# A causal mask carried partly on the free rows of a score product

**Profiler page.** The page is one execution under the profiler, slowest core; times in us unless marked ns, Lnnn a source line. Parts: engine busy times, 40 slices in busy tenths (PEclk is TensorE's granted clock), DMA queues, the critical chain, the costliest instruction groups (busy, mean ns, idle before and its releaser), DMA issues.

```text
span 644.6 us, 21271 instructions
## 1 busy us (share of the span) xinstructions
PE 596.4 (93%) x7312; PEld 425.7 (66%) x7312; DVE 567.4 (88%) x1821; ACT 542.3 (84%) x1043; POOL 455.8 (71%) x522
## 2 busy tenths in 40 slices
PE   2468999999999999999999999999999999999774
PEld 1125677777767777777767777777777777777552
DVE  5787999899989999899989999899989999889732
ACT  3338899889998899889998899889998899889871
POOL 4004698758877598668877598768877598768882
PEclk9769999999999999999999999999999999999998
DMA  9442333444334343433344343434344343433100
GB/s 263 103 98 51 89 80 87 96 100 100 78 91 100 82 100 87 100 95 95 83 96 100 81 100 86 100 79 105 84 100 101 76 101 92 100 92 92 36 1 17
DMA packets 67595, 58.27 MB, mean 90 GB/s; under 512 B 8608, under 2 KB 67104, under 8 KB 67488
## 3 DMA queue, kind: packets, MB, share of 16 engines
q1 hardware_dynamic: 67488, 56.91, 36.8%
HBM read 4.32 MB, written 2.10 MB: 10 GB/s over the span
## 4 chain that ended last, share of the span: by engine, by line
PE 66%; POOL 10%; issue 8%; ACT 8%; SPq 3%; DVE 3%; DMA 0%; POOLq 0%; ACTq 0%; DVEq 0%
PE job L721 22%; PE score L721 19%; PE y L721 13%; PE approx L721 8%; POOL p_lo L398 5%; PE job L756 3%; POOL fg L413 3%; ACT fr L492 2%; ACT p_hi L483 2%; POOL ft L410 2%; ACT p L476 2%; SPq L293 2%; SPq L309 1%; DVE approx L628 1%; PE approx L796 1%
## 5 line engine op out<-in xcount | busy, mean ns | idle before, releaser
L398 POOL TENSOR_TENSOR p_lo<-p,p_hi 128x512 f16<-128x512 f32 x256 | 305.8, 1199 | 123.5 <-ACT p_hi L483 122.8
L628 DVE CUSTOM_DVE_ANT_0 approx<-approx,maskb 128x512 f32<-128x512 f32 (+3 forms) x512 | 242.6, 506 | 21.3 <-PE approx L721 20.9
L476 ACT ACTIVATE p<-score 128x512 f32<-128x512 f32 x320 | 195.2, 610 | 47.9 <-PE score L721 46.2
L721 PE MATMUL score<-stack 128*128 128x512 f16 (+7 forms) x1024 | 221.4, 300 | 0.5 <-ACT p L476 0.4
L483 ACT ACTIVATE p_hi<-p 128x512 f16<-128x512 f32 x320 | 206.0, 644 | 1.7
L721 PE MATMUL y<-v_hi,p_hi 128*128 128x65 f16 x1280 | 149.3, 194 | 9.4 <-POOL p_lo L398 6.9
L721 PE MATMUL y<-v_lo,p_hi 128*128 128x64 f16 x1280 | 149.6, 193 | 0.0
L721 PE MATMUL y<-v_hi,p_lo 128*128 128x65 f16 x1280 | 149.5, 193 | 0.0
L721 PEld LDWEIGHTS y<-v_hi,p_hi 128*128 128x128 f16 x1280 | 120.4, 97 | 30.9 <-POOL p_lo L398 13.0
L721 PE MATMUL approx<-stack 128*128 128x512 f16 (+3 forms) x512 | 122.9, 303 | 9.3 <-DMA stack<-qk 5.5
L721 PEld LDWEIGHTS y<-v_lo,p_hi 128*128 128x128 f16 x1280 | 118.5, 98 | 8.6
(11 more groups left out here) (78 smaller groups left out, 945.0 us busy)
## 6 DMA issues: line engine op xcount, KB each, us to landing
stack<-qk SPq DMA_DIRECT2D x384, 128.0 KB, 2.4
xs<-x_dram SPq DMA_DIRECT2D x8, 256.0 KB, 5.5
out_dram<-res SPq DMA_DIRECT2D x8, 256.0 KB, 2.6
stack<-mrow SPq DMA_DIRECT2D x64, 2.0 KB
w_raw<-wqT_dram SPq DMA_DIRECT2D x1, 512.0 KB, 4.0
w_raw<-wkT_dram SPq DMA_DIRECT2D x1, 512.0 KB, 6.5
w_raw<-wvT_dram SPq DMA_DIRECT2D x1, 512.0 KB, 6.9
w_raw<-wo_dram SPq DMA_DIRECT2D x1, 512.0 KB, 8.7
```

The costliest lines, as they stand in the source:

```text
L398: pool.tensor_tensor(p_lo[:, p % 2, s], p32[:, p % 2, s], p_hi[:, p % 2, s], ALU.subtract).then_inc(p_lo_pool, 1)
L476: nc.scalar.activation(p32[:, p % 2, c * 512:(c + 1) * 512], score_bank[(CH * p + c) % 2][:, :], ACT.Exp, scale=SCALE).then_inc(exp_done, 1)
L628: last = V.tensor_tensor_reduce(src[:, at:at + w], src[:, at:at + w], maskb[:, T - w:T], 1.0, LOWEST, ALU.add, ALU.max, mx[:, b, h * TT + ...
L721: return nc.tensor.matmul(o, l, r, start=start, stop=stop)
```

**Old kernel.**

- time, median of 3 (lowest, highest): 647.99 us (645.93, 648.04)
- the profiled execution's own time: 646.37 us
- its span: 644.6 us
- mean granted TensorE clock: 0.983 of full speed
- TensorE matmuls (PE), busy: 596.4 us, 93%, 7312 instructions
- VectorE (DVE), busy: 567.4 us, 88%
- ScalarE (ACT), busy: 542.3 us, 84%
- GpSimd (POOL), busy: 455.8 us, 71%
- mask products `score<-maskT,idb`, 128 columns: 512
- other score products `score<-stack`: 1024
- first and last start of a score product: 44.9 and 624.0 us

**Reference program.**

```python
def attn(x, w_q, w_k, w_v, w_o):
    q = einsum('ntc,hdc->nhtd', x, w_q)          # k, v in the same way
    a = einsum('nhtd,nhsd->nhts', q, k) / sqrt(64)
    a = where(t < s, -inf, a)                    # causal mask
    a = softmax(a, axis=3)
    y = einsum('nhts,nhsd->nthd', a, v).reshape(n, t, -1)
    return y @ w_o

def ffn(x, Win, bin_, W1, b1, W2, b2, Wout, bout):
    s = einsum('btd,dm->btm', x, Win) + bin_
    h = relu(s[..., None] * W1 + b1)
    g = einsum('btmh,mh->btm', h, W2) + b2
    return einsum('btm,md->btd', g, Wout) + bout

xn = layernorm(x)
out = x + attn(xn, ...) + ffn(xn, ...)
```

**Patch.** The 128 rows of `mask_k` and `mask_q` are made once: `mask_q` has 65504 in row r at column r - 65, `mask_k` has -65504 in row r at the columns above r - 65 (rows 65 to 127 are used). GpSimd copies rows 64 to 127 of both into the second half of `K_MX` and `Q_MX`, for every one of the four stack buffers, each head and each block of 128 columns; then row 64 gets its 32 as before. A diagonal block's third product then runs over all 128 rows instead of 65, and adds about -4.3e9 where the key comes after the query, for the queries 0 to 62 of the block. The identity product masks the remaining 65 queries. Where a piece is wider than 128 columns, the third product is split: the diagonal block over 128 rows, and the columns behind it over 65 rows as before. The waits on the constants' semaphore move with the counts.

```diff
+    MOST16 = 65504.0
+    ROWS = P - D - 1
...
-        id16 = sb("id16", [P, P], f16)
+        mask_k = sb("mask_k", [P, P], f16)
+        mask_q = sb("mask_q", [P, P], f16)
...
                     if kind == "K":
+                        if which == 2:
+                            sp.wait_ge(consts, 16 + 2 * SB)
+                            sp.sem_inc(sp_on, 1)
                         if which >= 2:
                             maxima(which - 2, which - 2)
...
-            for m in (id32, id16, idb, maskb, maskT):
+            for m in (id32, mask_q, idb, maskb, maskT, mask_k):
                 pool.memset(m[:, :], 0.0).then_inc(consts, 1)
-            pool.wait_ge(consts, 5)
-            for m in (id32, id16, idb):
+            pool.wait_ge(consts, 6)
+            for m in (id32, idb):
...
-            pool.wait_ge(consts, 13)
+
+
+            pool.affine_select(out=mask_q[:, :], in_=mask_q[:, :], compare_op=ALU.not_equal, fill=MOST16, base=D + 1,
+                               pattern=[[1, P]], channel_multiplier=-1).then_inc(consts, 1)
+            pool.affine_select(out=mask_k[:, :], in_=mask_k[:, :], compare_op=ALU.is_ge, fill=-MOST16, base=-(D + 1),
+                               pattern=[[-1, P]], channel_multiplier=1).then_inc(consts, 1)
+            pool.wait_ge(consts, 15)
+            for s in range(SB):
+                for part, m in ((K_MX, mask_k), (Q_MX, mask_q)):
+                    pool.tensor_copy(stack[D:P, s, part, :, :].rearrange("p h (j t) -> p (h j) t", t=P),
+                                     m[D:P, :].unsqueeze(1).broadcast_to([P - D, 2 * TT, P])).then_inc(consts, 1)
+            pool.wait_ge(consts, 15 + 2 * SB)
             pool.memset(stack[D:D + 1, :, K_MX, :, :], MSC).then_inc(consts, 1)
...
-                        act.wait_ge(consts, 12)
+                        act.wait_ge(consts, 13)
...
             def turn_maxima(g, p):
                 if g == 0:
-                    pe.wait_ge(consts, 14)
+                    pe.wait_ge(consts, 16 + 2 * SB)
...
                     mm(dst[:, at:at + w], stack[:, s4, K_ST, h, s], stack[:, s4, Q_ST, h, t], True, False)
-                    mm(dst[:, at:at + P], idb[:, :], maskT[:, :], False, False)
-                    last = mm(dst[:, at:at + w], stack[0:D + 1, s4, K_MX, h, s], stack[0:D + 1, s4, Q_MX, h, t], False, True)
+                    mm(dst[:, at + ROWS:at + P], idb[:, :], maskT[:, ROWS:P], False, False)
+                    last = mm(dst[:, at:at + P], stack[:, s4, K_MX, h, s], stack[:, s4, Q_MX, h, s], False, w == P)
+                    if w > P:
+                        last = mm(dst[:, at + P:at + w], stack[0:D + 1, s4, K_MX, h, s],
+                                  stack[0:D + 1, s4, Q_MX, h, (j + 1) * P:T], False, True)
                     at += w
...
-                pe.wait_ge(consts, 10)
+                pe.wait_ge(consts, 15)
...
-                        pe.wait_ge(consts, 14)
+                        pe.wait_ge(consts, 16 + 2 * SB)
```

**Effect.** Run time went down by 1.0%.

| | before | after |
|---|---|---|
| time, median (lowest, highest) | 647.67 us (644.55, 648.04), 5 runs | 640.66 us (637.85, 640.68), 5 runs |
| ratio, 95% interval | | 0.9895 [0.9863, 0.9926] |
| span of the profiled execution | 644.6 us | 638.5 us |
| mean granted TensorE clock | 0.983 | 0.980 |

The account below looks back on a forecast made before the run. TensorE was taken as the limit between 60 and 600 us. From 648 us, 13 us less in its stream and 2.5 us back for the end and new waits gave 637.5 us, between 633.5 and 643.5.

Parts of the forecast that it names:

- The main cause: TensorE's stream between 60 and 600 us: it is the limit, and narrower mask products take 13.9 us off over 512 diagonal blocks.
- The split's price: Third products in TensorE's stream: splitting three blocks in four adds 384 matmuls, about 2 ns each over their columns, 0.8 us.
- allowance of 2.5 us for the end and the new waits: 2.5 us taken off the gain: the last 30 us aren't TensorE's, and VectorE, 94% busy, brings some new waits.
- the last 30 us: End of the kernel: not TensorE's, so covered with the new waits by the 2.5 us taken off.
- The setup: Opening: eight GpSimd copies, 15 us in all, end near 24 us, ahead of the need at 30.69 us; counted as nothing.
- The counter-case of the forecast: VectorE and ScalarE set the pace at once; GpSimd's copies hold the first maxima some 3 us: 650 us; slower: 0.04.

**Why the prediction was right in direction and range, and too large.**

The forecast was 637.5 us from 648, 10.5 us faster; measured were 640.66 from 647.67 us, 7.0 us faster (ratio 0.9895 [0.9863, 0.9926]).

**The main cause held: TensorE's list in the middle is the limit, and the narrow mask product makes it shorter.** The forecast took 27 ns for 63 columns from the distance between starts, 13.9 us over 512 blocks. Measured: the step of a mask product fell from 55.5 to 29.3 ns, 13.4 us. With nothing but the narrow product put into the kernel before, which leaves queries 0 to 62 of each diagonal block unmasked, it took 640.74 us against 645.59 us on the same chip, and its batches 71.64 us against 72.71, so the narrow product alone gives the shorter batch. Durations would have misled: that of a mask product fell only from 0.22 to 0.19 us. The Trainium skill, "TensorE: Matmul & The Clock Gate", section "Wait — 56ns, not 53.3ns?", gives the distance of back-to-back matmuls at the full clock as the columns over 2.4 GHz and about 2.5 ns; its 55.6 ns for 128 columns, and an estimate of 29.6 ns for 65 from the same rule, agree with the 55.5 and 29.3 ns of the traces.

**The split's price held.** The forecast had 384 matmuls more at 2 ns each, 0.8 us. The median steps of the third products give 0.8 us. With the setup, the split and the full mask product the kernel took 648.37 against 645.59 us, but a batch only 0.08 us more, 0.6 us over the eight.

**The step that failed is the allowance of 2.5 us for the end and the new waits, and the engine named for them.** TensorE's list lost 12.6 us and the span 6.1 us, so 6.5 us were given back: about 4.1 us in the seven batches ahead of the last, 1.7 us in the last and 0.7 us in the opening. The forecast had VectorE, 94% busy, in mind; at the waits that the traces show it was GpSimd, 71% busy over the span. That share is an average: in slots 2 and 3 of each batch (of its eight, one for a pair of heads) GpSimd has three feed-forward units a slot beside four remainders `p_lo`, the low f16 parts of the probabilities, and works without a pause, and TensorE, sooner at hand, waits there for a remainder. At these two places a batch lost 0.36 us before and 0.71 us after, while it got only 1.00 us shorter (72.71 to 71.71 us) where its list got 1.58 us shorter: 0.35 of the missing 0.58 us. Some 0.1 us more comes at the products that follow the next scores, and the rest is not placed. With GpSimd's feed-forward operations cut to 64 of 256 columns none of these waits was left ahead of the last batch, a batch took 70.82 us, and the time was 627.43 us, 0.9719 of the time before.

**The last batch gave nothing.** The forecast knew that the last 30 us aren't TensorE's; TensorE's long waits for `p_lo` began at 595 us, 49 us before the end. From the last batch's first feed-forward product to the end the kernel took 67.2 us before and 67.8 us after, while the list lost about 1.1 us there (the scores of some 5.4 of the batch's 8 pairs, of 1.58 us). These waits were 6.4 us of it before and 6.8 us after. With GpSimd's work cut they were 0.6 us and the stretch took 61.1 us, so GpSimd set the pace there. A lower clock took the rest: the granted clock fell to 1.2 GHz ahead of the last six output products, at 626.79 us, where before the change it fell after the first three; they took 2.52 us instead of 1.87, and the time from the last transposes of y to the end 11.96 us instead of 11.03, more than the 0.3 us that was gained up to there. The six products took 2.03 us with the setup and the full mask product, and 2.51 us with the narrow product alone, but each in a single execution: whether the lower clock comes from the change is not shown.

**The setup cost something after all.** The forecast counted nothing, since GpSimd would be done near 24 us, ahead of 30.69 us. GpSimd was done even sooner, at 16.05 us, with copies of 1.05 us instead of the 1.9 us that were taken. The cost came in another way: four VectorE operations that normalise x took 3.96 us instead of 1.12 while GpSimd copied, and the first score product came 0.6 us later, at 45.76 us. The kernel with the full mask and the setup shows the same (3.97 us, 45.97 us), and the kernel with the narrow product alone does not (1.12 us, 44.03 us). How much of the 0.6 us is the setup's is less sure, since the two kernels without it here differ by 1.1 us in this start. The counter-case of the forecast had this at 3 us; the normalised tiles were 1.9 us late, and most of that was absorbed before the first scores. The Trainium skill, "GPSIMD Engine Reference", section "8. Key points", states that GpSimd shares its SBUF interfaces with VectorE and contends with some of its instructions; the 1.12 and 3.96 us agree, and which kind of instruction these are no run here shows.

In sum the span's change is +0.3 us up to the first batch's feed-forward product (68.42 to 68.73 us), -7.0 us over seven batches, and +0.6 us from there to the end: -6.1 us.

**What to carry to other kernels.**

Cost a matmul by the distance between starts and not by its duration, and a cut in the busiest engine by how it stands in each stretch: here about half of the 12.6 us came off the span. For what gives the rest back, look for the places where the busiest engine already waits a little in every period, and see which engine works without a pause ahead of them; its share over the whole span (71% here) says nothing of that. In the middle the next cut is worth less: the narrow product took 1.7 us off the list of a batch and 1.07 us off the batch (72.71 to 71.64 us); leaving the mask product out altogether took another 1.9 us off the list and 0.94 us off the batch (to 70.70 us). Relief for GpSimd was worth 11 to 13 us to the changed kernel (0.9895 to 0.9719 of the time before).

**What was not expected of the hardware.**

GpSimd's copies of 64x1024 f16 took 1.03 to 1.05 us each, and while they ran, each of VectorE's four 128x128 f32 normalisations took about 1 us instead of 0.34 us (overlapping, 3.96 and 1.12 us for four): VectorE went on at the pace of the copies, which started about 1 us apart. The kernel before has a like case: while GpSimd's 1x4096 memset ran until 7.65 us, VectorE's 128x4 operation `std` took 2.56 us, from 5.12 to 7.68 us; after the change it took 0.76 us, from 4.86 to 5.62 us, and ended with the first copy (5.59 us).
